# Reordering the opening steps of a fused cross-attention and feed-forward kernel

### What does this kernel compute?

```python
def layer(x, ctx, q_pos, k_pos, mask):       # x, ctx: 32 x 128 x 256, f32
    n = layernorm(x)
    Q, K, V = heads(n @ W_q.T), heads(ctx @ W_k.T), heads(ctx @ W_v.T)   # 16 heads of 16
    scores = Q @ K.T * 0.25 - slope[head] * (q_pos[:, None] - k_pos[None, :])
    scores = where(mask == 0, -inf, scores)
    e = exp(scores - max(scores))
    attn = e / (1 + sum(e))
    x = x + (attn @ V) @ W_o.T
    h = butterfly(layernorm(x) @ W_exp + b_exp, up_weights)     # 1024 wide
    h = butterfly(gelu(h + up_bias), down_weights)
    return x + h @ W_con + b_con + down_bias
```

### Which lines change?

- GpSimd set both groups' `values` tiles to 1.0 as soon as the first reciprocal deviations (`rstd`) were made. Now the first tile is set after the first `xn` (the normalised tokens) is written, and the second in the next step.
- The second group's `x` is loaded between the weights. Its statistics and `rstd` are made in step -2, and its normalisation is applied behind the first keys' rests.
- VectorE's work on the positions is cut in three: scaling in step -2 between the two query rests, the first piece behind the second group's normalisation, the last two pieces behind the splitting of its turned tokens. The split of the fourth weight follows there; ScalarE rounds the third and fourth weights later.
- Positions of the first two groups are stored after the first half's six part loads are issued, and SyncE waits there for the stores before it issues the two position loads and the second half.
- TensorE runs 24 products of the identity with itself, broadcast to 512 columns, before the first step, and 6 more between the token transposes and the query projection of steps -2 and -1. Their result is not used.

```diff
                     if half == 0:
-                        if g.start == 0:
-                            sp.wait_ge(pos_stored, 32)
                         if g.start == 1:
...
                         wait_apart(sp, bank_full[0][1], use(0, "exp", attend) + GB * (half + 1))
-                    for side, st, pieces in ((0, q_stack[r], [(0, 0, 3), (3, 0, 2), (5, 0, 1)]),
-                                             (1, k_stack[r], [(0, 0, 3), (3, 1, 2), (5, 2, 1)])):
+                    sides = ((0, q_stack[r], [(0, 0, 3), (3, 0, 2), (5, 0, 1)]),
+                             (1, k_stack[r], [(0, 0, 3), (3, 1, 2), (5, 2, 1)]))
+                    for side, st, pieces in sides:
                         scr = part_scr[r, side, half].rearrange("a (i h) n -> (a i) (h n)", h=HH)
...
                                 .then_inc(stack_in[r][half], 16)
+                    if g.start == 0 and half == 0:
+
+                        sp.wait_ge(pos_split, 1)
+                        store_positions(0, 2)
+                        sp.wait_ge(pos_stored, 32)
+                    for side, st, _ in sides:
+                        to = st[:, half].rearrange("p h n -> p (h n)")
                         row = 6 * HD + (PARTS if side == 0 else 0)
...
                         move_max(attend, GB - 1)
-                    if project and project.start + 1 < G and (attend or not maxima):
+                    if project and project.start + 1 < G and (attend or value and not maxima):
                         load_x(project.n + 1, (project.start + 1) % 2)
...
                         load_ctx(g.n + 1)
-                    if project and project.start == 0:
-
-                        sp.wait_ge(pos_split, 1)
-                        store_positions(0, 2)
                     if g:
...
                         load_ctx(0)
+                    if w == 1:
+                        load_x(1, 1)
                 sp.dma_start(posi[:], pos).then_inc(pos_in, 16)
...
                         third_parts(value, (2, 3))
-                    if project and not maxima:
+                    if project and not value:
                         norm_rstd(pool, project.n)
+                        pool.wait_ge(xn_done, 1)
+                        nc.gpsimd.memset(values[0][:], 1.0).then_inc(ones_ready, 1)
+                    if value and value.start == 0:
+                        nc.gpsimd.memset(values[1][:], 1.0).then_inc(ones_ready, 1)
                     for u in range(GB):
...
                         norm_rstd(pool, G)
-                    if project and project.start == 0:
-                        for r in range(2):
-                            nc.gpsimd.memset(values[r][:], 1.0).then_inc(ones_ready, 1)
                     if project:
...
                             .then_inc(ctx_split[0], 1)
+                        if project.start == 0:
+                            norm_rstd(pool, 1)
                         third_parts(project, (0, 1))
...
-                for w in range(4):
-                    act.wait_ge(wa_in[w], 16)
-                    nc.scalar.activation(w_high_part[w][:], wa[:, w], ACT.Copy).then_inc(w_high, 1)
+                def take_weights(two):
+
+                    for w in two:
+                        act.wait_ge(wa_in[w], 16)
+                        nc.scalar.activation(w_high_part[w][:], wa[:, w], ACT.Copy).then_inc(w_high, 1)
+
+                take_weights((0, 1))
...
                         if value.start < 2:
-                            act.wait_ge(ones_ready, 2)
+                            act.wait_ge(ones_ready, value.start + 1)
                         take_values(value, 0)
...
                             nc.scalar.activation(ch[:, c], ctx_raw[:, c], ACT.Copy).then_inc(ctx_high, 1)
+                        if project.start == 0:
+                            take_weights((2, 3))
                     if butterfly == "up blocks":
...
-                def split_positions():
+                def scale_positions():
...
                                                 ALU.mult).then_inc(pos_val, 1)
+
+                def first_positions():
+
                     dve.wait_ge(pos_val, 2)
...
                     nc.vector.tensor_tensor(posr[:], posf[:], posp[:, :, 0], ALU.subtract).then_inc(pos_rest, 1)
+
+                def last_positions():
+
                     dve.wait_ge(pos_rest, 1)
...
                     dve.wait_ge(pos_mid, 1)
+                    nc.vector.tensor_tensor(posp[:, :, 2], posr[:], posp[:, :, 1], ALU.subtract).then_inc(pos_split, 1)
                     nc.vector.tensor_tensor(bias_sum[:], outb[:, 0], outb[:, 1], ALU.add).then_inc(bias_ready, 1)
-                    nc.vector.tensor_tensor(posp[:, :, 2], posr[:], posp[:, :, 1], ALU.subtract).then_inc(pos_split, 1)
...
                             make_rest(value, n)
+                    if keys_ahead and not maxima:
+                        norm_apply(dve, 1, 1)
+                        first_positions()
                     if keys_ahead and maxima:
...
                             reduce_max(maxima, i)
-                        if project and not maxima and i == 1:
+                        if project and not value and i == 1:
                             norm_apply(dve, project.n, project.n)
...
                             norm_stats(project.n, range(2 * i, 2 * i + 2))
-                        if project and i == (2 if maxima else 0):
+                        if project and i == (2 if maxima else 0) and (maxima or not value):
                             if not maxima:
...
                                                     ALU.subtract).then_inc(bank_free[0][c], 1)
+                    if project and project.start == 1:
+                        last_positions()
+                        split_weight(3)
                     if attend:
...
                         if project.start == 0:
-                            split_positions()
+                            dve.wait_ge(x_in[1], 16)
+                            norm_stats(1, range(GB))
+                            norm_measure(dve, 1)
                         if project.start == 1:
...
                                                         0.0, MASKED, ALU.is_equal, ALU.mult).then_inc(mask_ready, 1)
-                        for n in range(2):
-                            make_rest(project, n)
+                        make_rest(project, 0)
                         if project.start == 0:
                             split_weight(2)
-                            split_weight(3)
+                            scale_positions()
+                        make_rest(project, 1)
                     if attend and butterfly != "up mixes":
...
                 pe.wait_ge(ident_ready, 5)
+
+                def stay_busy(products):
+
+                    for _ in range(products):
+                        nc.tensor.matmul(PV.rearrange("p (h n) -> p h n", n=P), ident_bf[:, :],
+                                         ident_bf[:, None, :].to_broadcast([P, 4, P]), start=True, stop=True)
...
                     if project:
+                        if not maxima:
+                            stay_busy(6)
                         for c in range(2):
...
+                stay_busy(24)
                 opening(partial(step, True))
...
```

### What does the profiler show before the change?

The page is one execution under the profiler, slowest core; times in us unless marked ns, Lnnn a source line. Parts: engine busy times, 40 slices in busy tenths (PEclk is TensorE's granted clock), DMA queues, the critical chain, the costliest instruction groups (busy, mean ns, idle before and its releaser), DMA issues.

```text
span 502.1 us, 11099 instructions
## 1 busy us (share of the span) xinstructions
PE 453.4 (90%) x4208; PEld 382.6 (76%) x4208; DVE 319.7 (64%) x648; ACT 280.8 (56%) x533; POOL 186.5 (37%) x323
## 2 busy tenths in 40 slices
PE   0849849999999999999989896999999999999996
PEld 0645637887879788786866775998999989898985
DVE  5858738688796868868588666445536454545342
ACT  3433236677687777767568885444554444535452
POOL 4154324267586775853139432103113030303010
PEclk9979879999999999999979999999999999999999
DMA  8789797897949587587930000010101010101011
GB/s 250 262 234 224 230 234 245 240 255 194 240 155 225 176 213 189 171 212 250 258 81 4 5 1 3 1 44 1 42 0 42 0 42 0 42 0 42 0 43 42
DMA packets 28928, 61.38 MB, mean 122 GB/s; under 512 B 5090, under 2 KB 22242, under 8 KB 25314
## 3 DMA queue, kind: packets, MB, share of 16 engines
q1 hardware_dynamic: 28884, 60.77, 43.5%
HBM read 42.80 MB, written 17.56 MB: 120 GB/s over the span
## 4 chain that ended last, share of the span: by engine, by line
PE 70%; DVE 10%; DMA 8%; SPq 4%; issue 3%; POOL 2%; ACT 2%; DVEq 0%; POOLq 0%; ACTq 0%
PE psum L1411 18%; PE psum L1391 18%; PE psum L1202 13%; PE psum L1143 8%; PE psum L1158 5%; SPq L531 3%; DVE neg_max L905 2%; DMA attend_mem<-pos_scr 2%; DMA part_scr<-project_mem 2%; PE psum L1168 2%; DMA project_mem<-in_down_factors 2%; DMA odd_stack_mem<-pos_scr 2%; PE psum L1179 2%; PE psum L1230 1%; PE psum L374 1%
## 5 line engine op out<-in xcount | busy, mean ns | idle before, releaser
L1095 DVE TENSOR_TENSOR attend_mem<-odd_stack_mem,attend_mem 128x512 fp32r<-128x512 f32 x64 | 51.9, 813 | 78.5 <-ACT attend_mem L881 78.5
L1411 PEld LDWEIGHTS psum<-attend_mem,attend_mem 128*128 128x128 f32 x768 | 97.7, 191 | 5.0 <-issue 1.2
L1411 PE MATMUL psum<-attend_mem,attend_mem 128*128 128x256 f32 x768 | 100.2, 283 | 1.0 <-issue 1.0
L880 ACT ACTIVATE odd_stack_mem<-psum,hid_bias 128x512 f32<-128x512 f32 x64 | 44.1, 689 | 101.3 <-PE psum L1391 99.3
L1391 PE MATMUL psum<-project_mem,value_mem 128*128 128x512 f32 x384 | 98.0, 396 | 2.2 <-issue 1.4
L905 DVE TENSOR_REDUCE neg_max<-psum 128x4 f32<-128x512 f32 x128 | 81.7, 681 | 19.6 <-PE psum L1143 18.9
L1391 PEld LDWEIGHTS psum<-project_mem,value_mem 128*128 128x128 f32 x384 | 68.8, 188 | 15.9 <-issue 1.6
L708 POOL TENSOR_TENSOR odd_stack_mem<-x_all,bias_sum 128x1024 f32<-128x1024 f32 x8 | 19.5, 2433 | 153.5 <-DMA out_x<-odd_stack_mem 136.1
L732 ACT ACTIVATE exps_mem<-psum 128x512 f32<-128x512 f32 x128 | 68.9, 592 | 7.1 <-PE psum L1143 7.1
L1143 PE MATMUL psum<-odd_stack_mem,odd_stack_mem 102*128 102x128 bf16 (+1 forms) x512 | 42.1, 224 | 7.8 <-DMA odd_stack_mem<-pos_scr 5.3
L644 POOL TENSOR_TENSOR project_mem<-project_mem,project_mem 128x512 bf16<-128x512 f32 x32 | 37.6, 1185 | 28.6 <-ACT project_mem L777 28.5
(11 more groups left out here) (114 smaller groups left out, 723.8 us busy)
## 6 DMA issues: line engine op xcount, KB each, us to landing
part_scr<-project_mem SPq DMA_DIRECT2D x32, 384.0 KB, 4.4
attend_mem<-part_scr SPq DMA_DIRECT2D x16, 384.0 KB
odd_stack_mem<-part_scr SPq DMA_DIRECT2D x16, 384.0 KB
x_all<-in_x SPq DMA_DIRECT2D x8, 512.0 KB, 5.4
project_mem<-in_ctx_t SPq DMA_DIRECT2D x8, 512.0 KB, 6.6
attend_mem<-part_scr SPq DMA_DIRECT2D x16, 256.0 KB
odd_stack_mem<-part_scr SPq DMA_DIRECT2D x16, 256.0 KB
out_x<-odd_stack_mem SPq DMA_DIRECT2D x8, 512.0 KB, 2.9
```

The source lines that it names most:

```text
L880: nc.scalar.activation(gf[:, buf], HB[buf], ACT.Gelu, bias=hid_bias[:, c:c + 1])
L1095: nc.vector.tensor_tensor(gl[:, buf], gf[:, buf], gh[:, buf].bitcast(F32), ALU.subtract)\
L1411: last = nc.tensor.matmul(Y[b // 2][:, (b % 2) * DM:(b % 2 + 1) * DM], t[:, c % HID_BUFS, tok], w[:, c, :], start=(c == 0 and i == 0 and b ...
```

### What were the times without the change?

| what | value |
|---|---|
| time, median of three runs | 500.09 us |
| the profiled execution, its own time | 503.83 us |
| its span | 502.1 us |
| TensorE matmul busy | 453.4 us (90%) |
| VectorE busy | 319.7 us (64%) |
| ScalarE busy | 280.8 us (56%) |
| GpSimd busy | 186.5 us (37%) |
| TensorE busy in 0 to 12.5, 12.5 to 25, 25 to 37.5, 37.5 to 50 us | 0.00, 10.99, 6.10, 11.57 us |
| TensorE busy in 50 to 62.5, 62.5 to 75, 75 to 87.5, 87.5 to 100 us | 10.39, 5.96, 12.00, 12.50 us |
| DMA share in the first four of these stretches | 0.86, 0.79, 0.80, 1.00 |
| chain of waits around the second group's stacks | first ends 52.11 us; issues of the second group's loads from 59.62 us; their last landing holds TensorE until 72.11 us |

### Faster or slower?

Run time stayed within half a per cent, down by 0.45%.

The changed kernel takes 498.21 us (median of 12 executions, 496.44 to 500.28), the kernel before 499.97 us in the same comparison. The ratio is 0.9955, 95% interval 0.9936 to 0.9974: about 2.2 us (0.45%) faster. A second comparison gave the same median, 498.21 us, with a ratio of 0.9948 (0.9918 to 0.9978).

What follows compares the result with a forecast made beforehand. The first 52 us were taken to bound the gain, as the first group's scores wait for their stacks: last landing 52.1 - 49.3 = 2.8 us gained, passed on to the end, giving 497.3 us, range 494.3 to 500.2.

Steps and rivals of the forecast that it cites:

- The fills, about 3.0 us: First normalisation, opening: 4.37 us beside GpSimd's fills of `values`, 1.38 us later without them; about 3.0 us removed.
- The positions' 5.1 us replaced by some 2.7 us: VectorE ahead of the first rest: positions held it 17.54 to 22.65 us; second group's statistics and scaling replace them.
- Key parts 6.5 us earlier, at 22 us: First group's key parts: ready at 22 us instead of about 28.5, through fills, positions and faster query products together.
- DMA gives 2 us of it back before the loads start: DMA, 20 to 28 us: other transfers fill the gap, so loads start 4.5 us earlier, not 6.5.
- The new wait for the position store: Between the load halves: store queued behind six loads lands near 39.3 us; the second half is issued only then.
- From the store's landing to the last landing 10.0 us: Second half's loads: store lands near 39.3 us, the half near 49.3 us; a half's transfer takes about 7.3 us.
- The price of that wait: DMA between the load halves: the second half starts after an empty 2 us, waiting for the position store.
- First landing 2.8 us earlier, and all of it reaching the end: First group's last position load: 49.3 us instead of 52.1; what is gained there should reach the kernel's end.
- The strongest way to the other side: Position store 4 us later behind the loads, identity products holding up the transposes: no earlier second half, kernel 501 us.

### Why was the prediction right, and which of its steps missed?

The prediction said 497.3 us, 2.8 us below the 500.09 us then known. Measured are 498.21 us against 499.97 us, ratio 0.9955 (0.9936 to 0.9974). Direction and size hold. That the size came out so near is in part luck: several sizes within the sum missed in opposite senses. In what follows a group has landed when the last position row of its stacks is loaded, the key parts are the third bf16 parts of its keys, and the loads are those that bring the first group's stacks in, in two halves.

- **The main cause.** The gain comes from two small parts of the change together: GpSimd's fills no longer run beside the first normalisation (1.38 us instead of 4.37), and identity products keep TensorE busy ahead of the first projection (twelve query products in 2.99 us instead of 5.46). With the fills put back alone the kernel took 501.26 us (1.0017 of before, 0.9993 to 1.0042); without the identity products alone 501.05 us (1.0002, 0.9978 to 1.0026). The old kernel with only these two took 497.49 us (0.9928, 0.9891 to 0.9964). The new order of positions, second normalisation and x load gains nothing that these runs can measure. The 5.46 us go with the half clock: in a second trace of the kernel before the next group's twelve products take 5.46 us too, at a granted clock of 0.50, while at the opening the profile's granted clock reads 1.00 in both kernels and does not show the difference.
- **The fills, about 3.0 us: right.** In the kernel before, one of the four normalising instructions lasts 3.41 us, from 8.03 to 11.44 us, and the other three about 0.40 us each; the second fill ends at 11.29 us (9.49 + 1.80). The Trainium skill, page "SBUF — State Buffer", section "Who interferes with whom", says that VectorE and GpSimd share a port pair as an exclusive lock: a VectorE instruction in a two-port mode, which `tensor_scalar` can enter, and a GpSimd instruction exclude each other for a whole instruction. The trace agrees.
- **The positions' 5.1 us replaced by some 2.7 us: the second size too small.** The second group's statistics took 1.77 us and the scaling 1.79 us, together 3.6 us; the scaling alone took 0.87 us in the kernel before.
- **Key parts 6.5 us earlier, at 22 us: nearly right.** Their store is issued at 22.3 to 22.6 us instead of 28.5, some 6 us earlier. With the fills and the identity products alone it is issued at 26.2 us, so about 3.7 us of this are the new order's. The identity products were to act here; without them the key store came only 0.8 to 1.2 us later, but the loads behind it 1.6 to 1.8 us later.
- **DMA gives 2 us of it back before the loads start: wrong.** This was the term that the loads would start at 28.5 us, as query parts and x fill the gap ahead of the key store. They started at 27.0 and 27.1 us; from 33.0 us that is all of the 6 us.
- **The new wait for the position store: right in kind, its moment wrong.** The store was to land at 39.3 us, 10.8 us behind the start of the loads; it landed at 36.0 and 36.7 us, 9.1 and 9.5 us behind it. The DMA engines were nearly empty from 36 to 38 us; that such a gap would come was foreseen. Behind six loads the store took 4.1 to 5.1 us, and 1.9 us in the kernel before, where little was queued. The Trainium skill, page "DMA: Bandwidth & Descriptors", section "Queues, rings and completion order", says that each DMA engine takes the descriptors of a ring in order. The traces agree. Having the positions ready earlier does not help: with the second normalisation 1.7 us shorter the store went out behind the sixth load at 31.3 us, and the kernel took 498.53 us.
- **From the store's landing to the last landing 10.0 us: too short.** It took 11.2 and 11.9 us, so that the first group landed at 47.2 and 48.5 us, against 49.3 forecast. This eats half of the 3 us by which the store came earlier than forecast.
- **The price of that wait: larger than the prediction let see.** The prediction counted an empty 2 us in it. With the first group's position rows read from a constant, so that nothing is waited for, the second half's loads started at 31.45 us instead of 36.7 to 37.3, and the kernel took 493.47 us (0.9858, 0.9829 to 0.9888), 4.7 us less than the changed one. The new order's earlier loads (27.0 us, against 30.7 us with the old order) are lost there: the second half's loads start at 36.7 to 37.3 us with it and at 35.4 us without.
- **First landing 2.8 us earlier, and all of it reaching the end: wrong in both, in opposite senses.** The first group's stacks landed some 4 us earlier (51.9 to 47.9 us, two traces each). At the second group's landing 2.75 us were left; the prediction put the loss between the two at nothing. The two pairs of traces differ in it: 0.3 us in the first, 2.2 us in the second. In the second pair 1.3 us of it lie in the scores, which TensorE computed at a granted clock of 0.50 to 0.66 behind its wait, in the kernel before at 1.00. From the second landing to the end of the span pass 427.8 and 427.6 us after, 430.0 and 428.2 us before: nothing of the gain is lost there.
- **The strongest way to the other side** was a position store 4 us later still. It came 3 us earlier.

What stays open: by how much the new order itself costs or gains. The ratios 0.9955 and 0.9948 with it and 0.9928 without it have overlapping intervals. Neither the fills' move nor the identity products were tried by themselves in the old kernel, and the clock's part of the loss between the landings was read from traces and not isolated by a run.

### What carries over to other kernels?

When two engines share the start of a critical chain, look at what the idle-looking one does: two fills of 1.8 us on GpSimd cost VectorE 3 us on the way to the first projection. When a store and its load-back are moved behind large transfers, price the landing by what is queued ahead of it and count everything that the issuing engine holds back meanwhile. A gain read from one pair of traces needs a second pair: here the openings differed by 4.5 us in one and by 1.0 us in the other, while the medians differed by about 2.

### What did the runs show of the hardware that was not expected?

- **Four equal VectorE instructions, four durations.** The normalisation of 128x256 f32, four times, takes 1.38 us alone, 3.10 us beside two GpSimd subtractions, 4.67 to 4.84 us beside these and a fill, 4.28 to 4.44 us beside two fills.
- **The granted clock moves with TensorE's work, and so does where it falls.** The stretch of 20 to 32 us has a granted clock of 1.00 in the kernel before and 0.72 in the changed one; from 32 to 40 us it is 0.57 before and 1.00 after. The kernel before, then the changed kernel:

```profile
20.00:32.00 12.00, 7.63 (x40) 6.21 (x38) 9.84 (x21) 4.06 (x7) 6.61 (x6) 1.00 0.64 203
32.00:40.00 8.00, 5.96 (x19) 4.80 (x20) 4.68 (x7) 3.80 (x7) 1.28 (x1) 0.57 0.89 237
```
```profile
20.00:32.00 12.00, 6.39 (x27) 4.45 (x26) 11.64 (x13) 4.93 (x9) 6.28 (x5) 0.72 0.88 300
32.00:40.00 8.00, 7.12 (x36) 4.30 (x35) 6.33 (x8) 3.63 (x7) 2.90 (x3) 1.00 0.69 181
```

 With the early work done, TensorE is idle from 20.7 to 26.3 us in the changed kernel, and the half clock (1.2 GHz) comes within that wait (granted clock 1.00 from 20 to 22 us, 0.50 from 24 to 28 us). The second batch of six identity products ran into it: 2.68 us, where the first batch took 1.46. Of the first 24 products the loads of their weights start 0.43 us apart up to 6.2 us, and the last twelve take 2.50 us, 0.21 each. The Trainium skill, page "TensorE: Matmul & The Clock Gate", section "What's actually happening", describes a gate that activity releases. These durations agree; the granted clock in the profile's rows does not show this first step, as it reads 1.00 from the start.
- **A wait of the issuing engine holds back all that it issues.** The store's landing is waited for 3.6 to 4.6 us. Without the wait the second half's loads are issued 5.3 to 5.9 us earlier, the second group lands 2.3 to 4.1 us earlier and the kernel takes 4.7 us less, with an interval of some 1.5 us to either side of each of the two medians; how these figures hang together was not isolated.
